# A graph attention layer: which queue issues the plain loads and stores, and how the last head is transposed

**Profile.** How to read it: one execution, slowest core, us unless ns; L and a number is a source line. 1 busy time by engine, 2 the same in 40 slices (tenths; PEclk the granted TensorE clock), 3 DMA queues, 4 the chain that set the end, 5 groups by cost and what they waited for, 6 DMA issues and landing times.

```text
span 440.7 us, 8443 instructions
## 1 busy us (share of the span) xinstructions
PE 421.0 (96%) x3584; PEld 352.9 (80%) x3584; DVE 380.7 (86%) x431; ACT 378.8 (86%) x306; POOL 0.7 (0%) x6
## 2 busy tenths in 40 slices
PE   7889988799999999999999998999998899999997
PEld 6544435699888989888989887989887788988896
DVE  3997489899999999999989899998989979999820
ACT  5466799899999999999898999898999889899610
POOL 0000000000000000000000000000000000000000
PEclk9999999899999999999999999999999999999999
DMA  8600659999999999999999999999999999999950
GB/s 266 237 0 3 271 159 156 271 169 217 180 232 205 194 231 196 248 207 219 186 227 211 234 188 233 208 225 191 216 198 240 186 217 187 241 206 194 198 103 12
DMA packets 230742, 85.53 MB, mean 194 GB/s; under 512 B 221601, under 2 KB 227745, under 8 KB 228017
## 3 DMA queue, kind: packets, MB, share of 16 engines
q1 hardware_dynamic: 230560, 84.98, 94.4%
q10 hardware_dynamic: 144, 0.01, 0.0%
HBM read 27.27 MB, written 2.13 MB: 67 GB/s over the span
## 4 chain that ended last, share of the span: by engine, by line
PE 80%; DMA 7%; DVE 6%; ACT 5%; SPq 1%; issue 0%
PE f_ps L345 71%; DMA wt<-rows 5%; PE tp L324 4%; PE tp L312 4%; DMA wt<-in_x_dram 2%; ACT ht L431 2%; ACT e L451 1%; ACT e L443 1%; PE f_ps L288 1%; DVE ht L616 1%; DVE stats L561 1%; SPq L211 1%; ACT rows L467 1%; DVE e L600 1%; DVE e L644 1%; DVE adj_sb L592 1%
## 5 line engine op out<-in xcount | busy, mean ns | idle before, releaser
L345 PE MATMUL f_ps<-ht,wt 128*128 128x256 f16 x3072 | 340.1, 273 | 7.8 <-DMA wt<-rows 5.5
L345 PEld LDWEIGHTS f_ps<-ht,wt 128*128 128x128 f16 x3072 | 300.9, 98 | 45.2 <-issue 4.2
L644 DVE CUSTOM_DVE_ANT_0 e<-e,adj_sb 128x2048 f32<-128x2048 f32 x64 | 146.2, 2284 | 4.6 <-ACT e L443 1.9
L664 DVE SCALAR_TENSOR_TENSOR rows<-e,rows 128x2048 f16<-128x2048 f32 x53 | 121.4, 2291 | 16.4 <-ACT rows L467 15.6
L451 ACT ACTIVATE e<-e,neg_max 128x2048 f32<-128x2048 f32 x64 | 127.5, 1992 | 1.2 <-DVE neg_max L644 1.2
L443 ACT ACTIVATE e<-dst_rows,src_col 128x2048 f32<-128x2048 f32 x64 | 127.5, 1992 | 0.6 <-DMA dst_rows<-dst_dram 0.6
L467 ACT ACTIVATE rows<-e 128x2048 f16<-128x2048 f32 x38 | 72.6, 1912 | 2.7 <-DMA wt<-rows 1.4
L312 PE MATMUL tp<-adj_sb,rows 128*128 128x512 f16 x192 | 43.3, 379 | 6.1 <-DVE ht L616 5.2
L312 PEld LDWEIGHTS tp<-adj_sb,rows 128*128 128x128 f16 x192 | 17.9, 98 | 30.0 <-DVE ht L616 8.7
L684 DVE SCALAR_TENSOR_TENSOR x_out<-f_ps,row_inv,x_out 128x256 f32<-128x256 f32 x64 | 30.6, 478 | 12.1 <-PE f_ps L345 11.8
L459 ACT ACTIVATE wt<-tp 128x1024 f16<-128x1024 f32 x22 | 21.3, 1018 | 19.7 <-PE tp L324 19.7
(11 more groups left out here) (52 smaller groups left out, 69.1 us busy)
## 6 DMA issues: line engine op xcount, KB each, us to landing
adj_sb<-in_adj_dram SPq DMA_DIRECT2D x16, 1024.0 KB, 6.4
dst_rows<-dst_dram SPq DMA_DIRECT2D x4, 1024.0 KB, 7.9
x_out<-in_x_dram SPq DMA_DIRECT2D x16, 128.0 KB, 3.0
out_dram<-x_out SPq DMA_DIRECT2D x16, 128.0 KB, 2.7
wt<-rows SPq DMA_TRANSPOSE x106, 4.9
wt<-in_x_dram SPq DMA_DIRECT2D x3, 512.0 KB, 8.6
e<-in_L_gnn_W_dram SPq DMA_DIRECT2D x2, 512.0 KB, 5.6
rows<-in_L_gnn_a_dram SPq DMA_DIRECT2D x1, 1024.0 KB, 11.4
```

Of the source, the lines that this page charges most:

```text
L345: last = pe.matmul(f_ps[:, h, 0:D], weights(t, h)[:, w_part, c, :], ht[:, ht_part, c, h * D:(h + 1) * D], start=(c == 0 and w_part == ht_p ...
L644: nc.vector.tensor_tensor_reduce(e[:, h, :], e[:, h, :], adj_sb[:, t % 2, :], -1.0, FLT_MAX, ALU.add, ALU.min, neg_max[:, h:h + 1]).then_i ...
L664: nc.vector.scalar_tensor_tensor(rows16[:, u, 1], e[:, h, :], W_SCALE, rows16[:, u, 0], ALU.mult, ALU.subtract).then_inc(lo_of_rows[u], 1)
```

**Timings so far.**

| | before |
|---|---|
| time, median of 3 runs | 443.69 us (441.95 to 443.95) |
| the profiled execution: its own time, its span | 442.51 us, 440.7 us |
| TensorE busy | 421.0 us (96%) |
| VectorE, ScalarE busy | 380.7 us (86%), 378.8 us (86%) |
| GpSimd busy | 0.7 us |
| chain that ended last: TensorE, DMA, SyncE's queue | 80%, 7%, 1% of the span |
| SyncE's hardware queue | 84.98 MB, 94.4% of 16 DMA engines' span |
| median us from issue to landing: transpose, adjacency, x, result | 4.9, 6.4, 3.0, 2.7 |
| issues: transposes, adjacency, x, results | 106, 16, 16, 16 |

**Reference program.**

```python
h   = maximum(layernorm(x), 0)
ht  = (h @ W).reshape(N, 4, 256).transpose(1, 0, 2)
src = einsum('hnd,hd->hn', ht, a[:, :256, 0])
dst = einsum('hnd,hd->hn', ht, a[:, 256:, 0])
e   = leaky_relu(src[:, :, None] + dst[:, None, :], 0.01) + adj[None]
att = softmax(e, axis=-1)
out = x + einsum('hij,hjd->hid', att, ht).mean(axis=0)
```

**Patch.** The loads of the adjacency and of x and the stores of the results are issued by GpSimd, in a program of its own with the same semaphores. The load of the first adjacency tile waits there for the last batch of x; the second waits for the last product of `h @ W`, as before. Each later adjacency load follows the store and the x load of its iteration and waits for the maxima of the tile whose buffer it takes. SyncE keeps the first loads, the spread of the target scores and all transposes. Head 3 of the last tile is split and transposed by DMA, like head 3 of every third tile.

```diff
--- before.py
+++ after.py
@@ -44,7 +44,7 @@
 
     def by_rows(t, h):
 
-        return h < HEADS - 1 or t % 3 == 2
+        return h < HEADS - 1 or (t % 3 == 2 or t == TILES - 1)
 
     row_heads = [(t, h) for t in range(TILES) for h in range(HEADS) if by_rows(t, h)]
 
@@ -192,18 +192,6 @@
 
         @block.sync
         def _(sp):
-            def load_adj(t):
-                wait(sp, max_done, HEADS * (t - 1))
-                sp.dma_start(adj_sb[:, t % 2, :], adj[bass.ts(t, P), :]).then_inc(adj_in[t % 2], 16)
-
-            def load_x(t):
-                wait(sp, out_written[t % 2], 16 * (t // 2))
-                sp.dma_start(x_out[:, t % 2, :], x[bass.ts(t, P), :]).then_inc(x_in[t % 2], 16)
-
-            def store(t):
-                sp.wait_ge(acc_step, HEADS * (t + 1))
-                sp.dma_start(out[bass.ts(t, P), :], x_out[:, t % 2, :]).then_inc(out_written[t % 2], 16)
-
             def turn(t, h):
                 wait(sp, sums_done, heads_before(t - 1, h) + 1)
                 for part, halves in enumerate((hi_of_rows, lo_of_rows)):
@@ -220,9 +208,6 @@
                     x_batch_in[k], 16)
             sp.dma_start(a_sb.rearrange("p h s d -> p (h s d)"), a.rearrange("h d o -> o (h d)").to_broadcast(
                 [P, HEADS * 2 * D])).then_inc(a_in, 16)
-            load_adj(0)
-            load_x(0)
-            load_x(1)
             for k in range(BATCHES):
                 sp.wait_ge(rows_ready, k + 1)
                 sp.dma_start(dst_dram[:, COLS * k:COLS * (k + 1)],
@@ -233,31 +218,46 @@
             for t in range(TILES):
                 if t > 0 and by_rows(t - 1, HEADS - 1):
                     turn(t - 1, HEADS - 1)
-                turn(t, 0)
-                if t >= 2:
-                    store(t - 2)
-                turn(t, 1)
-                if t >= 2:
-                    load_x(t)
-                if t == 0:
-                    sp.wait_ge(group_in_tp, TILES)
-                    load_adj(1)
-                turn(t, 2)
-                if t + 2 < TILES:
-                    load_adj(t + 2)
+                for h in range(HEADS - 1):
+                    turn(t, h)
             if by_rows(TILES - 1, HEADS - 1):
                 turn(TILES - 1, HEADS - 1)
-            store(TILES - 2)
-            store(TILES - 1)
-            for u in range(2):
-                sp.wait_ge(out_written[u], 16 * (TILES // 2))
 
         @block.gpsimd
         def _(pool):
+            def load_adj(t):
+                wait(pool, max_done, HEADS * (t - 1))
+                nc.gpsimd.dma_start(adj_sb[:, t % 2, :], adj[bass.ts(t, P), :]).then_inc(adj_in[t % 2], 16)
+
+            def load_x(t):
+                wait(pool, out_written[t % 2], 16 * (t // 2))
+                nc.gpsimd.dma_start(x_out[:, t % 2, :], x[bass.ts(t, P), :]).then_inc(x_in[t % 2], 16)
+
+            def store(t):
+                pool.wait_ge(acc_step, HEADS * (t + 1))
+                nc.gpsimd.dma_start(out[bass.ts(t, P), :], x_out[:, t % 2, :]).then_inc(out_written[t % 2], 16)
+
             nc.gpsimd.memset(ident[:, :], 0.0).then_inc(ident_zero, 1)
             pool.wait_ge(ident_zero, 1)
             nc.gpsimd.affine_select(out=ident[:, :], in_=ident[:, :], compare_op=ALU.not_equal, fill=1.0,
                                     base=0, pattern=[[-1, P]], channel_multiplier=1).then_inc(ident_ready, 1)
+            pool.wait_ge(x_batch_in[BATCHES - 1], 16)
+            load_adj(0)
+            load_x(0)
+            load_x(1)
+            pool.wait_ge(group_in_tp, TILES)
+            load_adj(1)
+            load_adj(2)
+            for t in range(1, TILES):
+                if t >= 2:
+                    store(t - 2)
+                    load_x(t)
+                if t + 2 < TILES:
+                    load_adj(t + 2)
+            store(TILES - 2)
+            store(TILES - 1)
+            for u in range(2):
+                pool.wait_ge(out_written[u], 16 * (TILES // 2))
 
         @block.tensor
         def _(pe):
```

**Predicted.** TensorE was taken to set the time in the long part, only sometimes waiting; 443.69 - 2.5 (waits) - 1.9 (last head) + 1.0 (last store) = 440.3 us. Predicted: 440.5 us, range 436.5 to 446.5.

**After the run.** The changed kernel took 467.81 us, the median of six runs (456.71 to 487.62), beside 443.43 us for the kernel before. The profiled execution is the quickest of all, so what follows explains 14.0 us of span and not the whole difference of the medians.

What follows compares the result with a forecast made beforehand.

Steps and rivals of the forecast that it cites:

- On another queue it shares the same DMA engines ... I expect the waits to shrink by half, 2.5 us.: In the long part, TensorE's 5.5 us of waits for transposed weights shrink by 2.5 us; the adjacency's megabyte remains.
- SyncE's own issue times: On SyncE's queue, the change removes its time for the adjacency load, 0.58 us, and for x, 1.12 us.
- The slower way it named: Early adjacency draws out transposes of heads 1 and 2; TensorE waits more in 14 tiles: about 449.5 us; slower, chance 0.20.
- The last head: At the end, TensorE's 16 transposes go and two DMA transposes land before TensorE wants head 3: 1.9 us gained.
- The last store from GpSimd: At the kernel's end, the last store comes from GpSimd; no row prices it, estimated at 1 us more.

**Why the prediction was wrong.**

The forecast was 440.5 us, faster, with 436.5 to 446.5 as the range; measured were 467.81 us against 443.43. The main cause is the adjacency on GpSimd's DMA queue. Its 1 MB loads and SyncE's transposes are then in the DMA engines together, and both slow down. Moving the adjacency alone cost 25.5 us (469.4 us), while the same loads moved early within SyncE's own queue cost 5.4 us; moving only x and the results cost 2.0 us, and the last head alone gained 1.9 us.

- **"On another queue it shares the same DMA engines ... I expect the waits to shrink by half, 2.5 us."** This is the step that failed. The forecast took sharing as neutral: the same bytes, the same time, only SyncE's issue times saved. TensorE's waits for transposes went from 5.5 to 12.3 us in the change's quickest execution, and to 24.0 us with the adjacency alone on GpSimd. There the load of tile 2 and two transposes took 24 us to land; for 19 us the engines moved 69 GB/s, where the kernel before moved 206. Some 630 of 1,598 transpose packets, of 18 ns when alone, took about 320 or 640. One added wait, which holds that load until the transposes of head 2 of tile 0 have landed, brought 469.4 us down to 452.0: so about 17 of the 25 us were that one meeting. The Trainium skill ("DMA: Bandwidth & Descriptors", Queues, rings and completion order) says that a DMA engine takes the queues in turn by packets. The times fit waits for one or two adjacency packets (309 ns), but with six slowed transpose packets to each adjacency packet, turns of one packet each aren't borne out by the trace.
- **SyncE's own issue times**, which the forecast took off SyncE's queue, 0.58 us for a load and 1.12 for x. They did leave SyncE, and it gained nothing: its issues of transposes took 342.7 us in all and not 297.1, so its queue waited for TensorE 37.3 us and not 54.5. The Trainium skill ("DMA: Bandwidth & Descriptors", Issuing engines are not separate DMA queues) has DMAs of all issuers interleave on the same 16 engines, with nothing saved but the issuing time; the trace agrees, and shows a loss besides.
- **The slower way it named**, the early load drawing out the transposes of heads 1 and 2 for 449.5 us, was the right direction. The load moved early in SyncE's own queue gave 449.35 us, but that this is the forecast's number is luck: the forecast had TensorE wait half a microsecond more in each of 14 tiles (its sum gives 449.7), and the trace has six waits for transposes, 11.7 us in all, one of them 4.1. In the kernel before, a load begins 12.0 us after its tile's last maxima, since it queues behind transposes; with GpSimd it begins at 2.6. What was missing is that two queues mix what one keeps in order: microseconds in which both kinds of packets start number 51 in the changed kernel and 36 in the kernel before. A 20% chance was too little for it.
- **The clock** was in no term. After TensorE's first waits in the tiles its granted clock fell to half: for 6.8 us from 82.0 us on and for 3.4 us from 95.6 in the changed kernel, and for 3.4 us from 81.2 in the kernel before. That is 6.8 us more at half clock, worth at most 3.4 us.
- **The last head**, transposed by DMA and not by TensorE, forecast at 1.9 us gained: measured alone 1.86 us (ratio 0.994 to 1.000). Right.
- **The last store from GpSimd**, allowed 1 us: 4.6 us in the changed kernel's trace, 3.3 with x and results alone moved. Behind the last output the store lands some 0.6 us later than from SyncE; the rest is GpSimd's closing instruction, 3.99 and 2.67 us, where SyncE's took 0.01. That term was mis-sized, and the page before had no row for it.

Three things stay open. Which meetings become slow, and how the engines come to slow both kinds, isn't settled: most loads pass in 4 to 5 us on either queue, and a few stick. Nor is it settled whether GpSimd's queue is special: a load of over 10 us was seen on it alone (11.1 us in the changed kernel, 20.7 with the adjacency alone moved), while on ScalarE's queue the longest took 7.7 us and early on SyncE's 7.0, in one profile each; and the added wait was tried with the adjacency alone moved, not in the changed kernel. And whether a second queue would cost nothing at the very place of the kernel before wasn't shown. On GpSimd, loads starting 8.7 us after the maxima cost 16.5 us and at 15.8 us cost 9.9, so the place doesn't order the times; on ScalarE's hardware queue at 1.8 us the cost was 8.6, which can't be told from the 5.4 on SyncE's own queue at 6.2 us. No second queue tried was free.

**What to carry to other kernels.**

A queue is an order. If DMA transposes of small packets feed the bounding engine and the DMA engines are near full, a bulk load in the same queue goes between them in a known order; on another queue it may start among them and slow both. Before moving it, look for where its packets will start and which transposes are then under way, and keep a wait if it must not meet them. And mind the end: here the last store was better issued by SyncE, which closed in 0.01 us, than by GpSimd.

**What the runs showed of the hardware.**

- Transposes (256-byte packets) and 8 KB loads on two queues can fall into a state in which 84 transpose packets and 6 load packets a microsecond get through (82 to 101 us, adjacency alone on GpSimd), when either alone runs at 1,120 and about 40.
- GpSimd's closing instruction after its last store took 3.99 and 2.67 us; SyncE's took 0.01 us. In the four kernels where GpSimd issued the adjacency alone it took 7.6 to 15.0 us, from 380 to 390 us on, while the other engines still worked. Where GpSimd issued no DMA it took 0.40 us.
- A DMA issued by ScalarE left before the exponentials ahead of it in the program had even begun: one was issued at 328.72 us, 0.05 us after the maxima it waits for, and those exponentials began at 331.37.
- The start of GpSimd's store to its first packet was 1.1 us, of SyncE's 0.8 us. The Trainium skill, "DMA: Bandwidth & Descriptors", Latency and other measured facts, has about 1 us and 0.6 us to the first byte: the order agrees; the measured ones count from the start of the issuing instruction.
